# Moving eight columns of row transfers from GpSimd's indirect DMAs to SyncE, with 16 row numbers per register load

### What does this kernel compute?

```python
edge_index = jnp.stack([src, dst])
h = jnp.maximum(_layernorm(x, axis=-1), 0.0)
x = x + _L0_gnn_ref(h, edge_weight, edge_attr_3, edge_index, L0_gnn_w1, L0_gnn_b1, L0_gnn_w2, L0_gnn_b2)
h = jnp.maximum(_layernorm(x, axis=-1), 0.0)
x = x + _L1_gnn_ref(h, edge_index, L1_gnn_w, L1_gnn_fc_w, L1_gnn_fc_b, L1_gnn_bias)

# layer 0: gather h[src], message per edge, scatter-add over dst
out = out.at[dst].add(msg)
# layer 1: attention over the edges of each src
hp = jnp.einsum('nf,hfo->hno', h, w)
e = leaky_relu(a_src[:, src] + a_dst[:, dst] + fc_b[0])
e = jnp.exp(e - seg_max.T[:, src])
att = e / seg_sum.T[:, src]
msg = att[:, :, None] * hp[:, dst, :]
out = segment_sum(msg, src).mean(heads) + bias
```

### Which lines change?

SyncE writes three columns of chunk 0 in place of two, and it also gathers the last dst column of chunks 3, 5, 7, 9, 11, 12 and 13 of layer 1, a row of 64 numbers at a time; GpSimd leaves these out. The row numbers of a column are first copied to DRAM and back, so that they lie along one partition of the new tile sp_idx, and are then read into registers 16 at a time. The gathered rows are issued between the fill tiles, in pieces of 10, 10 and 44 rows behind the three tiles of a chunk. VectorE waits for them on two semaphores of their own before it joins such a chunk.

```diff
--- before.py
+++ after.py
@@ -40,7 +40,10 @@
 RECORD = 8
 DMA = 16
 LANES = 5
-SP_COLS = 2
+SP_LOAD = 16
+SP_PIECES = ((0, 10), (10, 20), (20, 64))
+SP_COLS = 3
+SP_CHUNKS = (3,5,7,9,11,12,13,)
 GATHERED = DMA * GROUP
 
 
@@ -152,7 +155,8 @@
 
 def l_landed(n):
 
-    return GATHERED * lane_chunks(n % LANES) + 2 * GATHERED * (n // LANES + 1)
+    by_sp = sum(m in SP_CHUNKS for m in range(n % LANES, n + 1, LANES))
+    return GATHERED * lane_chunks(n % LANES) + 2 * GATHERED * (n // LANES + 1) - DMA * by_sp
 
 
 def sort_slots():
@@ -189,6 +193,7 @@
         pay_dram = nc.dram_tensor("pay_dram", [P * SORT_COLS], F32).ap()
         records = nc.dram_tensor("records", [SLOTS, RECORD], F32).ap()
         dist_row = nc.dram_tensor("dist_row", [COLS, P], F32).ap()
+        sp_idx_dram = nc.dram_tensor("sp_idx_dram", [SP_COLS + len(SP_CHUNKS), P], I32).ap()
         states = nc.dram_tensor("states", [SLOTS, STATE], F32).ap()
 
 
@@ -323,6 +328,7 @@
         pay = sb("pay", [P, COLS])
         idx_dst_s = sb("idx_dst_s", [P, COLS], I32)
         idx_out = sb("idx_out", [P, COLS], I32)
+        sp_idx = sb("sp_idx", [SP_COLS + len(SP_CHUNKS), P], I32)
         masks = sb("masks", [P, CHUNKS, HEADS, SEEDED])
         before = sb("before", [1, 1])
         unsorted = sb("unsorted", [P, 1])
@@ -417,7 +423,8 @@
         masked, joined, summed_up = ([sem(f"{n}{k}") for k in range(2)] for n in ("masked", "joined", "summed_up"))
         ended, ends_turned, chained, carried = map(sem, ("ended", "ends_turned", "chained", "carried"))
         carry_out = [sem("carry_out0"), sem("carry_out1")]
-        singles_out = sem("singles_out")
+        singles_out, sp_idx_out, sp_idx_in = map(sem, ("singles_out", "sp_idx_out", "sp_idx_in"))
+        singles_in = [sem("singles_in0"), sem("singles_in1")]
         rows_ready = sem("rows_ready")
         scattered = [sem(f"scattered{k}") for k in range(LANES)]
         sorting, sorted_out, srcorder_in, idx_ready = map(
@@ -585,17 +592,32 @@
                             pair_load(m + 1)
                         pair_store(m)
 
+            def sp_indices(first, columns, there):
+
+                for k, column in enumerate(columns, first):
+                    sp.dma_start(sp_idx_dram[k].rearrange("(p o) -> p o", o=1), column).then_inc(sp_idx_out, DMA)
+                end = first + len(columns)
+                sp.wait_ge(sp_idx_out, DMA * end)
+                sp.dma_start(sp_idx[first:end], sp_idx_dram[first:end]).then_inc(sp_idx_in, DMA)
+                sp.wait_ge(sp_idx_in, DMA * there)
+
+            def sp_rows(k, first, end, most, move):
+                for p in range(first, end, SP_LOAD):
+                    _, at = nc.values_load_multi_w_load_instructions(
+                        sp_idx[k:k + 1, p:min(p + SP_LOAD, end)], engines=[mybir.EngineType.SP],
+                        min_val=0, max_val=most,
+                        skip_runtime_bounds_check_because="the vector engine computes them from node numbers")
+                    for q, row in enumerate(at):
+                        move(p + q, row)
+
+            sp_indices(0, [idx_dst[:, GROUP - 1 - k:GROUP - k] for k in range(SP_COLS)], 1)
             for b in range(2):
                 sp.wait_ge(tile_out[b], DMA * len(TILES) // 2)
             sp.wait_ge(dumps_in, DMA)
             sp.wait_ge(rows_ready, 1)
-            for p in range(P):
-                _, at = nc.values_load_multi_w_load_instructions(
-                    idx_dst[p:p + 1, GROUP - SP_COLS:GROUP], engines=[mybir.EngineType.SP], min_val=0, max_val=2 * NODES + SLOTS - 1,
-                    skip_runtime_bounds_check_because="the vector engine computes them from node numbers below NODES")
-                for k, row in enumerate(at):
-                    c = GROUP - SP_COLS + k
-                    sp.dma_start(halves1[bass.ds(row, 1)], rows[p:p + 1, c]).then_inc(singles_out, DMA)
+            for k in range(SP_COLS):
+                sp_rows(k, 0, P, 2 * NODES + SLOTS - 1, lambda p, row: sp.dma_start(
+                    halves1[bass.ds(row, 1)], rows[p:p + 1, GROUP - 1 - k]).then_inc(singles_out, DMA))
 
             sp.wait_ge(sorting, SORT_STEPS)
             sorted_pairs(sorted_out, srcorder_in, key_ext[:], pay[:])
@@ -615,10 +637,28 @@
             for k in range(LANES):
                 sp.wait_ge(scattered[k], s_landed(k, lane_chunks(k)))
             fill_load(0)
+            sp.wait_ge(idx_ready, 3)
+            sp_indices(SP_COLS, [idx_dst_s[:, (n + 1) * GROUP - 1:(n + 1) * GROUP] for n in SP_CHUNKS], 2)
+
+            def sp_gather(n, first, end):
+                if n in SP_CHUNKS:
+                    if first == 0 and n >= 2:
+                        sp.wait_ge(l_joined, n - 1)
+                    sp_rows(SP_COLS + SP_CHUNKS.index(n), first, end, NODES, lambda p, row: sp.dma_start(
+                        lring[p:p + 1, n % 2, 2 * GROUP - 1], nodes1[bass.ds(row, 1)]).then_inc(singles_in[SP_CHUNKS.index(n) % 2], DMA))
+
             for m in range(len(TILES)):
                 if m + 1 < len(TILES):
                     fill_load(m + 1)
                 fill_store(m)
+                n, (first, end) = m // FILL_TILES + 1, SP_PIECES[m % FILL_TILES]
+                if n <= len(TILES) // FILL_TILES:
+                    sp_gather(n, P // 2 + first, P // 2 + end)
+                    sp_gather(n + 1, first, end)
+            n = len(TILES) // FILL_TILES + 1
+            sp_gather(n, P // 2, P)
+            for n in range(n + 1, CHUNKS):
+                sp_gather(n, 0, P)
             for b in range(2):
                 sp.wait_ge(fill_out[b], DMA * len(TILES) // 2)
                 sp.wait_ge(state_out[b], DMA * CHUNKS // 2)
@@ -714,7 +754,7 @@
                 if n >= 2:
                     pool.wait_ge(l_joined, n - 1)
                 for k, idx in enumerate((idx_src, idx_dst_s)):
-                    for t in range(GROUP):
+                    for t in range(GROUP - (k == 1 and n in SP_CHUNKS)):
                         c = n * GROUP + t
                         pool.indirect_dma_start(lring[:, b, k * GROUP + t], None, nodes1,
                                                 bass.IndirectOffsetOnAxis(ap=idx[:, c:c + 1], axis=0)
@@ -1487,6 +1527,9 @@
 
             def normalize(n, b):
                 dve.wait_ge(gathered[n % LANES], l_landed(n))
+                if n in SP_CHUNKS:
+                    k = SP_CHUNKS.index(n)
+                    dve.wait_ge(singles_in[k % 2], DMA * P * (k // 2 + 1))
                 dve.tensor_reduce(joined_rows, lring[:, b].rearrange("p s (two f) -> p s f two", two=2), AX.X, ALU.add
                                   ).then_inc(l_joined, 1)
                 dve.wait_ge(l_joined, n + 1)
```

### What does the profiler show before the change?

One profiled execution on the slowest core, in us unless ns is written; L12 is line 12 of the kernel. 1 busy time (PEld: TensorE's weight loads), 2 busy tenths in 40 slices (PEclk: granted clock), 3 DMA queues, 4 the chain that ended last, 5 costly groups with the idle time before them and its releaser, 6 DMA issues.

```text
span 1252.6 us, 11418 instructions
## 1 busy us (share of the span) xinstructions
PE 539.1 (43%) x2732; PEld 453.2 (36%) x2732; DVE 828.5 (66%) x1957; ACT 413.1 (33%) x1375; POOL 943.8 (75%) x992
## 2 busy tenths in 40 slices
PE   0699999999941110014434333444222412130000
PEld 0388887788830000014434333444222412130000
DVE  7879997999979997068898889865362433610000
ACT  3757765877413332012222222333021220200000
POOL 7777777777777777777777777777777777777776
PEclk9999997999985555555555555555555555555555
DMA  6999999210000001245555665421201102010000
GB/s 173 210 246 252 236 236 241 59 42 16 14 14 14 14 13 28 91 134 187 175 183 181 208 192 195 155 65 48 59 18 53 55 18 58 13 43 11 12 11 11
DMA packets 149932, 124.72 MB, mean 100 GB/s; under 512 B 120308, under 2 KB 131221, under 8 KB 143652
## 3 DMA queue, kind: packets, MB, share of 16 engines
q1 hardware_dynamic: 116052, 87.99, 23.7%
q0 software_dynamic: 31504, 22.24, 9.0%
q10 hardware_dynamic: 2304, 13.72, 2.6%
HBM read 65.38 MB, written 62.09 MB: 102 GB/s over the span
## 4 chain that ended last, share of the span: by engine, by line
POOL 46%; issue 15%; POOLq 0%
POOL arena L719 30%; POOL out_dram L727 15%; POOL halves L704 1%; POOLq L178 0%; POOL end_state L745 0%; POOL out_dram L749 0%; POOLq L724 0%; POOLq L731 0%; POOLq L711 0%; POOLq L744 0%; POOLq L737 0%
## 5 line engine op out<-in xcount | busy, mean ns | idle before, releaser
L727 POOL DMA_INDIRECT out_dram<-rows,idx_out x196 | 190.8, 973 | 59.7 <-issue 59.7
L704 POOL DMA_INDIRECT halves<-rows,idx_dst x194 | 190.2, 980 | 59.2 <-issue 58.9
L719 POOL DMA_INDIRECT arena<-halves,idx_src x196 | 185.3, 946 | 61.5 <-issue 61.5
L719 POOL DMA_INDIRECT arena<-halves,idx_dst_s x196 | 185.0, 944 | 59.7 <-issue 59.7
L646 POOL DMA_INDIRECT rows<-in_x_dram,idx_src x182 | 173.8, 955 | 55.5 <-issue 55.5
L972 PE MATMUL psM<-w2p,arena 65*128 65x384 f32 x392 | 174.4, 532 | 28.6 <-ACT arena L807 17.9
L983 PEld LDWEIGHTS psR<-prods,ident 128*128 128x128 f32 x896 | 128.3, 201 | 42.8 <-DVE prods L1280 5.1
L1063 PE MATMUL psR<-ident,hd 128*128 128x128 f32 x112 | 30.9, 432 | 227.4 <-DVE hd L1547 227.4
L983 PE MATMUL psR<-prods,ident 128*128 128x112 f32 x896 | 127.2, 283 | 3.0 <-DVE prods L1280 3.0
L1490 DVE TENSOR_REDUCE arena<-arena 128x896 f32<-128x1792 f32 x14 | 28.5, 2033 | 145.5 <-DMA arena<-halves,idx_dst_s 145.5
L1063 PEld LDWEIGHTS psR<-ident,hd 128*128 128x128 f32 x112 | 22.7, 240 | 228.9 <-DVE hd L1547 228.9
(11 more groups left out here) (237 smaller groups left out, 1494.1 us busy)
## 6 DMA issues: line engine op xcount, KB each, us to landing
halves<-paired SPq DMA_DIRECT2D x24, 1024.0 KB, 7.0
paired<-halves SPq DMA_DIRECT2D x24, 1024.0 KB, 8.0
states<-hd ACTq DMA_DIRECT2D x14, 952.0 KB, 3.9
paired<-in_x_dram SPq DMA_DIRECT2D x24, 512.0 KB
out_dram<-prods SPq DMA_DIRECT2D x24, 512.0 KB, 3.1
arena<-dist_row SPq DMA_DIRECT2D x14, 448.0 KB
halves<-rows SPq DMA_DIRECT2D x256, 0.1 KB
halves<-in_x_dram SPq DMA_DIRECT2D x1, 3152.0 KB
```

Of the source, the lines that this page charges most:

```text
L704: pool.indirect_dma_start(halves1, bass.IndirectOffsetOnAxis(ap=idx_dst[:, c:c + 1], axis=0), rows[:, c], None).then_inc(scattered[n % LAN ...
L719: pool.indirect_dma_start(lring[:, b, k * GROUP + t], None, nodes1, bass.IndirectOffsetOnAxis(ap=idx[:, c:c + 1], axis=0)).then_inc(gather ...
L727: pool.indirect_dma_start(out, bass.IndirectOffsetOnAxis(ap=idx_out[:, c:c + 1], axis=0), rows[:, c], None, bounds_check=bound, oob_is_err ...
```

### How long did it take before?

| what | before |
|---|---|
| median of three runs | 1255.71 us |
| the profiled execution's own time | 1254.44 us |
| its span | 1252.6 us |
| GpSimd (POOL) busy | 943.8 us (75%) |
| VectorE (DVE) busy | 828.5 us (66%) |
| TensorE matmul (PE) busy | 539.1 us (43%) |
| ScalarE (ACT) busy | 413.1 us (33%) |

### Faster or slower?

The kernel now needs 3.7% more time.

The changed kernel took 1301.55 us (median of four runs, 1298.87 to 1304.1), the kernel before, run beside it, 1254.7 us (1253.65 to 1256.62): a ratio of 1.0371, with a 95% interval from 1.0344 to 1.0398. The profiled execution took 1302.56 us, its span is 1300.7 us.

What follows compares the result with a forecast made beforehand. The prediction took GpSimd's stream of indirect DMAs to bound the kernel: 1255.7 - 10.0 us of removed columns = 1245.7 us, with SyncE's added work hidden. It predicted 1246 us, range 1242 to 1257.

Steps and rivals of the forecast that it cites:

- GpSimd's stream sets the end, and eight columns less are 10.0 us.: GpSimd's indirect DMAs: one scatter column and seven gather columns fewer take 1.27 + 7 x 1.25 = 10.0 us off.
- A load of 16 numbers takes 1.5 to 3 us, a row 0.4 to 0.5 us.: SyncE's added work: assumed register load and row times, from about 1.0 us per two-number load and 0.3 us per store.
- The rows of layer 0 end before GpSimd's last scatter.: SyncE in layer 0: starts some 5 us later, 384 rows take 155 to 190 us, ending by about 480 us.
- 64 rows take 26 to 32 us in a chunk of 35 us.: SyncE in layer 1: 64 rows issued beside the fill tiles in each 35 us chunk, with a thin margin.
- A late fill load can hold VectorE some us per chunk, but that stays hidden.: Layer 1 fill tiles: VectorE delayed some us per chunk, hidden because GpSimd needs only the join of the chunk before the last.
- The stated way to the other side: SyncE's loads at 0.5 us per number: 384 rows take 315 us, kernel about 1340 us or more; slower given 0.11.

### Why was the prediction wrong?

The forecast was 1246 us, 10 us faster; measured were 1301.55 against 1254.7 us. The main cause of the slowdown is SyncE's queue in the first nine chunks of layer 1. It issues in the order of the program, and it can't hold 64 single rows and three fill tiles, which take it 40.4 us, in the 35 us of a chunk. Its rows and its fill loads come late, VectorE falls behind, and GpSimd, the engine that sets the end, waits 57.3 us for VectorE's joins and for the stored fill tiles, against 10.0 us of removed work.

- "GpSimd's stream sets the end, and eight columns less are 10.0 us." Right, as far as it was tested. With the late chunks 11, 12 and 13 alone (and the scatter column), four columns and 5.0 us, the kernel took 1249.62 against 1254.58 us.
- "A load of 16 numbers takes 1.5 to 3 us, a row 0.4 to 0.5 us." No row of before had a load of 16. It was cheaper, 1.23 us in layer 0, but a row without its load took 0.40 us and more, not the 0.3 us of a store that the forecast had read from the kernel before, whose load took 0.75 us and not 1.0. The two errors partly cancelled by luck: a row with its share of the load came to 0.49 us in layer 0 and 0.51 us in the long run of 448 rows behind the fill tiles, the top of the estimate or just above it. The Trainium skill, "DMA: Bandwidth & Descriptors", section "Latency and other measured facts", gives a floor of about 600 ns for such a load, and the trace agrees: 652 ns at the least for two numbers. The Trainium skill, "Runtime: NRT & Kernel Launch", section "Instruction fetch mechanics", has about 200 ns per register, for the runtime's own register loads, which the page's section "The ~15µs preamble/postamble breakdown" puts down to HBM; here, from SBUF, 14 more numbers added 1.230 - 0.747 = 0.48 us, 35 ns each, and the measured figure decides.
- "The rows of layer 0 end before GpSimd's last scatter." Right: at 482.7 us, although SyncE's first load came 15 us later than before (294.2 against 279.5 us), not 5.
- "64 rows take 26 to 32 us in a chunk of 35 us." Mis-sized, and here the sum broke: they took 38 us, 28 for the rows and 10 for their loads. Pieces of 10, 10 and 44 rows need five register loads where 64 / 16 makes four, and among the fill DMAs such a load took 1.9 us in the median, up to 3.9. The DMAs of three fill tiles add 2.6 us. With the rows sent into a tile that nobody reads, SyncE still took 40.3 us of its own for each chunk and waited 2.0 us more for VectorE, 42.3 in all, 7 more than there are, and GpSimd still waited 28.0 us.
- "A late fill load can hold VectorE some us per chunk, but that stays hidden." This was the failed step. I set a delay per chunk against a slack that exists only once: about 32 us until GpSimd needs the join (before, the join of chunk 0 ended at 542.2 us and the gathers of chunk 2 began at 573.8 us) and 20 us until it needs the last fill tile (issued at 830.5 us and stored some 3 us later, while the first put began at 853.5 us). A delay of 22 us in every second chunk adds up and passes both. With chunk 3 alone of the early ones (and chunks 11, 12 and 13) the same long chunk of 55 us cost nothing (1247.87 us); with chunks 3, 5 and 7 the kernel took 1299.26 us.
- Not seen at all: what happens when VectorE's join waits for SyncE's last row. The rows of the piece before end 13 us after the join of chunk 2 (623.2 against 610.2 us), the 44 rows that the join of chunk 3 needs come behind the third fill store, 31 us after it, and they end after 55 us. The join waits 16 us for them, and SyncE then waits 9 us for VectorE's next fill tile. From the join of chunk 2 to that of chunk 8 the changed kernel took 276.8 us where the kernel before took 209.9. SyncE's own time makes 32.8 of the 66.9 us more, and its waits for VectorE, mostly of this kind, 34.1 us. Pieces of 16, 32 and 16 rows, which also need one load less per chunk, brought the kernel to 1282.69 us.
- The stated way to the other side, a load that costs 0.5 us for each number, did not happen (16 numbers took 1.23 us); the time came out slower by another way.

What is left open: what the place of the rows costs by itself. The run with other pieces missed its expected range by 8 us, and it also had fewer register loads: 14.7 of its 19.2 us of gain over the six chunks are time of the loads, 4.2 us are waits of SyncE for VectorE.

### What carries over to other kernels?

Before work is moved to an idle-looking queue, add up everything that this queue issues in one period of the stage, register loads and the waits between them included, and compare the sum with the period. From 540 to 860 us SyncE seemed idle in the kernel before, as its waits there show:

```profile
SPq L611 <- DVE prods L1486: 306.2, 26, 44.8
```

Yet a chunk of 35 us less 2.6 us for its fill DMAs leaves some 32 us, and the added rows with their loads took 38. A slack of one chunk covers a delay that occurs once, not one that recurs. Work that the queue did where it had nothing else to issue was free here: with three late chunks moved, 384 rows at 0.504 us each went unnoticed, and the 5.0 us of their three columns and the scatter column came back in full.

### What did the runs show that I had not expected?

In these runs the time of a register load depended more on what was issued before it than on how many numbers it read. These are the loads of the kernel before (2 numbers, from 128 partitions), and of the changed kernel in layer 0, among the fill tiles, and in the late run (10 to 16 numbers), durations in ns as min/median/max:

```profile
L593 SPq TENSOR_LOAD <-idx_dst x128: 652/747/922, 279.5 to 488.2; - x128
```

```profile
L606 SPq TENSOR_LOAD <-sp_idx x24: 1169/1230/1502, 294.2 to 475.0; - x24
...
L606 SPq TENSOR_LOAD <-sp_idx x36: 1000/1863/3919, 583.2 to 902.7; - x36
...
L606 SPq TENSOR_LOAD <-sp_idx x27: 1143/1242/1278, 910.9 to 1126.2; - x27
```

Eight times as many numbers cost 65% more time, while the load among the fill DMAs rose to 1.86 us in the median and 3.9 us at most. These 36 loads are of two kinds: the 22 right behind a fill store took 2.11 us in the median (1.17 to 3.92), the 14 behind a row 1.12 us (1.00 to 1.24). One of the first kind, of 10 numbers, and two of the second, behind rows of the piece of 44:

```profile
L606 SPq TENSOR_LOAD <-sp_idx x1: 3054/3054/3054, 633.6 to 633.6; - x1
...
L606 SPq TENSOR_LOAD <-sp_idx x2: 1002/1114/1227, 651.1 to 659.7; - x2
```

Why a load takes longer behind a fill store was not tested.
